# A decoder kernel on 8 cores: first attention in two halves, one vector/weight rounding per loop unit, one root on GpSimd

## Chip, cores and metric

The program runs on one Trainium2 chip, on all 8 cores at once. Each core computes 128 of the 1024 output rows (2 sequences of 512 tokens, 128 rows for each core). The metric is the device time of the slowest core in microseconds, as a median of runs.

## The reference, cut to what matters

The function is a decoder of two layers, each with an attention, a cross-attention and a mixture of experts, with a layernorm behind every step:

```
x = _layernorm(x + _L0_attn_ref(x, ...))
x = _layernorm(x + _L0_xattn_ref(x, ctx_768, ..., mask))
x = _layernorm(x + _L0_ffn_ref(x, ...))      # shared + top 2 of 8 experts, gelu
x = _layernorm(x + _L1_attn_ref(x, ...))     # delta-rule recurrence
x = _layernorm(x + _L1_xattn_ref(x, ctx_768, ctx_768, ...))
x = _layernorm(x + _L1_ffn_ref(x, ...))      # shared + top 2 of 8 experts, silu
```

The first attention mixes, for each token, the same token of the two sequences: in its reference the first axis of x (length 2) is the sequence axis of the attention. So its softmax has two values and is written as a tanh. The cross-attention has 16 heads of 64 over 77 context rows:

```
q = xn @ Wq
kv = context @ Wkv
dots = where(mask, einsum('bhnd,bhmd->bhnm', q, k) * scale, -inf)
attn = softmax(dots)
out = einsum('bhnm,bhmd->bhnd', attn, v)
return out.reshape(...) @ Wo + bo
```

## The kernel before, in words

Each engine has one instruction stream written by hand, and semaphores join them. There is no scheduler: an engine runs its instructions in the order of its block, and a wait holds up all that is written behind it on that engine. The 512 tokens of a core's sequence lie as HT = 4 tiles of 128.

**Stage A, the first attention (to about 24 us).** VectorE (DVE) norms x and the other sequence's x (`apply`, L901), TensorE (PE) turns both (`turn`, L1422), ScalarE (ACT) takes them out of PSUM with gain and bias (L523). PE makes the queries (L1439), the keys and values of the difference (L1443, L1444), the sum over each head (L1447) and the values (L1448), each as one product over all 512 tokens. DVE and ACT work between them on all 512 tokens at a time (L1040, L1046, L1048; L555, L558, L560). PE projects (L1458), DVE adds (L1055) and norms (`norm_twice`, L922 to L923, then `inv_sqrt`, eight small linked instructions, then `apply`, L901, into z and then res).

**Folding the cross-attention's weights.** Keys from the context (L1453), turned query weights (L1466), values from the context (L1475), folded keys (L1483, 16 products), and "output values", the context's values times the output weights (L1497, `b_out_values`, 17 products in three groups). ACT takes each out of PSUM (L567, L573, L579, L587, L594). `B_FOLD` numbers these steps for the semaphores b_fold_ps and b_fold.

**Stage B, the attention loop (25 to 59 us).** Eight units u of 8 heads and 128 tokens. In step i PE makes the scores of unit i (`b_scores`: mask L1521 and product L1524, two banks), turns the probabilities of unit i - 3 (L1532), and after each second unit projects (L1573). DVE takes the maximum of unit i (L1082), the sum and the reciprocal of unit i - 1 (L1088, L1089), and copies turned probabilities (L1078). ACT makes the exponentials of unit i - 1 (`b_exp`, L605, 8 instructions) and copies turned probabilities (L619). GpSimd (POOL) weighs the probabilities of a unit (L439). PE's scores of unit u wait for the exponentials of unit u - 2, as they use the same two banks.

Beside the loop, the expert weights are rounded to f16: ACT makes the high part (`high_c`, L529), DVE the low part (`split_c`, L1064, two inputs in SBUF), five of them placed by the table `BESIDE`. `keep_warm` (L1428) issues matmuls with no use but PE's activity; the table W has their counts.

**Stage C, the experts (63 to 113 us)** follows with PE full. Behind it DVE norms twice again and PE turns z for the recurrence (`turn(G)`, L1422), which ACT takes out (L523). ACT in that place rounds three weights of the last stage first (L535 and L542, three pairs). POOL clears four rooms there (L453 to L457) behind a wait for the experts' last sum.

All loads are issued by SyncE (SP) in one list at the start: x, x_oth, ident, cols, wa, head8, ctxT, wxkv, rows0, wxq, mask, wxo, then the expert weights.

## Time and profile before

| what | us |
|---|---|
| median of 3 runs | 196.96 (196.73 to 197.39) |
| the profiled execution, its own time | 195.66 |
| its span, first to last instruction of the slowest core | 193.7 (all cores 193.1 to 193.7) |

The span is one execution seen by the profiler on its slowest core. Busy time of an engine is the sum of its instructions; the chain that ended last is followed back from the last instruction, so its shares say what set the end.

### The profile page before, as it was taken

The page shows a single profiled execution, that of the slowest core. Times are in us where ns is not written, and L with a number is a line of the kernel's source. Part 1 is how long each engine was busy: PE and PEld are TensorE (multiplying, and loading weights), DVE is VectorE, ACT ScalarE, POOL GpSimd, SP SyncE. Part 2 cuts the span into 40 slices and gives each one's busy share as a digit, 9 for nine tenths or more (in the row PEclk, how much of TensorE's full clock was granted, in tenths as well). Part 3 has the DMA queues.
Part 4 walks back from the last instruction along what each step waited for, and adds up shares of the span by engine and source line. Part 5 has one row for each costly group of instructions (what it writes and reads, how often), then busy time and mean ns, then how long its engine had stood idle before and what let it go on. Part 6 is the DMA issues. An engine that isn't in the chain of part 4 may idle for free.

```text
span 193.7 us, 5390 instructions; the slowest of 8 cores (193.1 to 193.7 us)
## 1 busy us (share of the span) xinstructions
PE 177.9 (92%) x2192; PEld 127.3 (66%) x2192; DVE 138.6 (72%) x396; ACT 132.9 (69%) x296; POOL 52.8 (27%) x53
## 2 busy tenths in 40 slices
PE   7999999899967999999999998999999998899890
PEld 2348886578754577667777864675986544559790
DVE  1935967888595588999999998899422355448973
ACT  3126879998942899998999998776444863415550
POOL 6400002333322000000050030320898445023461
PEclk9999999999999999999999999999999999999999
DMA  5989999804003000303059510000000000000000
GB/s 118 224 160 323 331 344 340 216 15 122 0 11 110 3 0 12 113 5 122 2 129 262 151 74 0 3 5 0 3 7 3 3 0 0 3 2 3 0 5 14
DMA packets 7376, 15.69 MB, mean 81 GB/s; under 512 B 1955, under 2 KB 4235, under 8 KB 7256
## 3 DMA queue, kind: packets, MB, share of 16 engines
q1 hardware_dynamic: 7352, 15.35, 27.3%
q8 instruction: 17, 0.28, 0.6%
q14 instruction: 7, 0.06, 0.1%
HBM read 15.28 MB, written 0.07 MB: 79 GB/s over the span
## 4 chain that ended last, share of the span: by engine, by line
PE 64%; DVE 21%; ACT 6%; issue 4%; POOL 3%; POOLq 0%; DVEq 0%; ACTq 0%
PE ps L1637 12%; PE ps L1626 12%; PE ps L1428 7%; PE ps L1753 5%; ACT arena L605 3%; PE ps L1524 2%; PE ps L1422 2%; PE ps L1497 2%; PE ps L1573 2%; DVE hid L1290 2%; PE ps L2005 2%; PE ps L1830 2%; POOL rt L433 2%; DVE cwf L1064 1%; DVE sm L1088 1%
## 5 line engine op out<-in xcount | busy, mean ns | idle before, releaser
L1428 PE MATMUL ps<-warm 128*128 128x512 f16 (+1 forms) x143 | 35.5, 389 | 1.2 <-DVE warm L1021 1.2
L1637 PEld LDWEIGHTS ps<-cwf,arena 128*128 128x128 f16 x432 | 24.8, 98 | 1.9
L433 POOL TENSOR_TENSOR rt<-rt,minus_half 128x1 f32<-128x1 f32 (+3 forms) x11 | 10.0, 905 | 58.1 <-DVE rt L1156 37.3
L1637 PE MATMUL ps<-cwf,arena 128*128 128x128 f16 x432 | 25.4, 219 | 0.0
L652 ACT ACTIVATE hid<-ps,fb 128x512 f32<-128x512 f32 x36 | 24.0, 689 | 2.0 <-PE ps L1626 1.8
L1140 DVE SCALAR_TENSOR_TENSOR arena<-hid,arena 128x512 f16<-128x512 f32 x36 | 23.1, 686 | 2.9 <-ACT arena L657 2.9
L1626 PE MATMUL ps<-arena,cwf 128*128 128x512 f16 x108 | 24.8, 379 | 0.0
L1428 PEld LDWEIGHTS ps<-warm 128*128 128x128 f16 x143 | 14.1, 103 | 15.1 <-issue 2.6
L657 ACT ACTIVATE arena<-hid 128x512 f16<-128x512 f32 x36 | 21.8, 637 | 0.0
L439 POOL TENSOR_TENSOR arena<-arena,sm 128x616 f32<-128x616 f32 (+1 forms) x8 | 9.5, 1187 | 37.9 <-DVE sm L1089 37.9
L1626 PEld LDWEIGHTS ps<-arena,cwf 128*128 128x128 f16 x108 | 10.3, 99 | 11.2 <-ACT arena L635 0.2
L605 ACT ACTIVATE arena<-ps,sm 128x77 f32<-128x77 f32 x64 | 15.0, 395 | 0.0
L495 POOL TENSOR_TENSOR arena<-arena 128x1152 f16<-128x1152 f32 x5 | 11.7, 2364 | 3.4 <-ACT arena L542 3.4
L2005 PE MATMUL ps<-hid,arena 128*128 128x128 f16 x162 | 10.5, 219 | 0.9 <-DVE hid L1396 0.9
L1573 PE MATMUL ps<-arena 128*128 128x128 f32 (+1 forms) x80 | 10.4, 279 | 0.5 <-DVE arena L1078 0.5
L1130 DVE SCALAR_TENSOR_TENSOR pre<-ps,comb,pre 128x128 f32<-128x128 f32 x36 | 10.6, 342 | 0.4 <-PE ps L2019 0.2
L1573 PEld LDWEIGHTS ps<-arena 128*128 128x128 f32 (+1 forms) x80 | 9.6, 191 | 1.7 <-DVE arena L1078 1.4
L1524 PE MATMUL ps<-arena,xT 128*128 128x308 f32 x32 | 10.6, 421 | 0.0
L535 ACT ACTIVATE arena<-arena 128x1152 f16<-128x1152 f32 x9 | 10.4, 1156 | 0.0
L2005 PEld LDWEIGHTS ps<-hid,arena 128*128 128x128 f16 x162 | 9.4, 98 | 1.5 <-DVE hid L1396 1.2
L1082 DVE TENSOR_REDUCE sm<-ps 128x8 f32<-128x616 f32 x8 | 6.4, 795 | 4.9 <-PE ps L1524 4.9
L1335 DVE TENSOR_TENSOR arena<-ps,arena 128x64 f32<-128x64 f32 x14 | 3.1, 224 | 9.3 <-PE ps L1830 9.3
(297 smaller groups left out, 352.5 us busy)
## 6 DMA issues: line engine op xcount, KB each, us to landing
arena<-in_fw SPq DMA_DIRECT2D x9, 576.0 KB, 4.5
arena<-in_cw SPq DMA_DIRECT2D x5, 512.0 KB, 18.1
hid<-in_cw SPq DMA_DIRECT2D x4, 512.0 KB, 11.9
wx<-in_wxkv SPq DMA_DIRECT2D x1, 768.0 KB, 7.4
tabs<-in_tabs SPq DMA_DIRECT2D x1, 764.0 KB, 17.5
wx<-in_wxq SPq DMA_DIRECT2D x1, 512.0 KB, 10.2
wx<-in_wxo SPq DMA_DIRECT2D x1, 512.0 KB, 11.0
rows<-in_rows SPq DMA_DIRECT2D x1, 452.0 KB, 15.6
```

Of the source, the lines that this page charges most:

```text
L433: nc.gpsimd.tensor_tensor(y, v, minus_half[0:rows, 0:1].to_broadcast([rows, n]), ALU.pow).then_inc(s("v_root"), 1)
L495: nc.gpsimd.tensor_tensor(fw[:, 1, e, :], f_stage[:, e % FSLOTS, :], fw[:, 0, e, :], ALU.subtract).then_inc(s("f_split_pool"), 1)
L605: ins = nc.scalar.activation(unit(u)[:, j, :], score_ps(u)[:, j // UC, j % UC, :], ACT.Exp, bias=per_head(u, B_MAX)[:, j:j + 1])
L652: nc.scalar.activation(hid[:, g % 2, c, :], ps[:, c, :], ACT.Gelu_apprx_tanh, bias=fb1[:, g, c:c + 1], scale=1.0 / (XS * WS)).then_inc(s(" ...
L657: nc.scalar.activation(hp[:, g % 2, 0, c - 1, :], hid[:, g % 2, c - 1, :], ACT.Copy, scale=HS).then_inc(s("c_high"), 1)
L1140: nc.vector.scalar_tensor_tensor(hp[:, g % 2, 1, c, :], hid[:, g % 2, c, :], HS, hp[:, g % 2, 0, c, :], ALU.mult, ALU.subtract).then_inc(s ...
L1428: mm(ps[:, bank, at:at + w], warm[:, 0:128], warm[:, 0:w], start=start, stop=True, skip_group_check=not start)
L1524: ins = mm(ps[:, bank, 0:UC * CTX], xT[:, 128 * t:128 * t + 128], b_z[:, o:o + UC * CTX], start=False, stop=True, skip_group_check=True)
L1573: ins = mm(ps[:, Y_BANK[t], 0:128], b_pT[0:w, k, :], b_vo[0:w, k, :], start=(k == 0), stop=(k == XK - 1))
L1626: ins = mm(ps[:, c, :], cw[:, p, g, 128 * c:128 * c + 128], xs[:, q, :], start=(i == 0), stop=(i == 2))
L1637: ins = mm(out, hp[:, g % 2, p, c, 128 * t:128 * t + 128], cw[:, q, g, F0 + D * c:F0 + D * c + D], start=(first and i == 0), stop=(c == C0 ...
L2005: ins = mm(ps[:, 2 + 2 * (g % 2) + up, P * c:P * c + P], fw[:, p, g, o:o + P], f_xs[:, q, :], start=(i == 0 and c == 0), stop=(i == 2), sk ...
```

## The change

It has these parts.

1. **Stage A in halves.** Every step of the first attention between the first norm and the projection is done for tokens 0 to 255 and for 256 to 511 apart (`A_HALVES`), in banks of their own. The add and the statistics behind it too; the mean, the root and the norm stay whole. The cast of the mask moves from before the add to between the two results of the norm.
2. **Order of PE's folding work.** One group of context keys stands between the two projections. One of the two groups of context values stands behind `turn(X)`. The output values of group 0 leave the place before the first scores: the three groups stand in steps 1, 2 and 3 of the loop, and four warm matmuls of step 2 go.
3. **ACT and DVE beside the loop.** ACT rounds one weight before the loop (not two), and one in each of the steps 1 to 8; one group of output values is taken out in each of the steps 1 to 3. `BESIDE` moves DVE's low parts from steps 0, 1, 3, 4, 5 to steps 0, 2, 3, 5, 6.
4. **Behind the experts.** The four roots that z needs are made by POOL, the four that res needs by DVE's `inv_sqrt` on 4 values. z is written after five of the eight linked instructions. POOL no longer waits for the experts' last sum before it clears its first two rooms, and its root stands before the clearing of the room in hid (1024 elements).
5. **Loads.** wa is issued before cols. Three pairs share a semaphore: ident and cols, ctxT and wxkv, mask and wxo; who needs one waits for both.
6. **Warm matmuls**: 17 for 19 at the start, 2 for 3 at each of two places in stage A.

```diff
-W = (19, 2, 4, 5, 3, 18, 4, 1, 19, 3, 3, 12, 8, 3, 17, 3, 0, 5, 2, 0, 3, 2, 4, 3, 3, 6)
+W = (17, 2, 4, 5, 3, 18, 4, 1, 19, 3, 3, 12, 8, 3, 17, 3, 0, 5, 2, 0, 3, 2, 4, 2, 2, 6)
...
                  ("ident", ident[:, :], a["ident"]),
+                 ("wa", wa[:, :, :], a["wa"]),
                  ("cols", cols[:, :], a["cols"]),
-                 ("wa", wa[:, :, :], a["wa"]),
...
+        TOGETHER = {"ident": ("ident", "cols"), "cols": ("ident", "cols"), "ctxT": ("ctxT", "wxkv"),
+                    "wxkv": ("ctxT", "wxkv"), "mask": ("mask", "wxo"), "wxo": ("mask", "wxo")}
...
+        A_HALVES = [(h, slice(2 * P * h, 2 * P * h + 2 * P), range(2 * h, 2 * h + 2), 4 * h) for h in range(2)]
...
             root(1, K_SQ, K_ROOT, CTX)
-            pool.wait_ge(s("c_acc"), NE - 1 + HT)
             nc.gpsimd.memset(inv_x[:, :], 0.0).then_inc(s("d_zero"), 1)
             pool.wait_ge(s("d_zero"), 1)
             nc.gpsimd.memset(inv_x[:, 0:HB * CH:CH + 1], 1.0).then_inc(s("d_zero"), 1)
+            root(HT, rt[:, 0, HT:2 * HT], rt[:, 2, HT:2 * HT])
             nc.gpsimd.memset(d_L, 0.0)
...
+            for h, q, _, b in A_HALVES:
+                a_out(h, q, b, "a_own_ps", xT, "a_own", scale=col("a_g"), bias=col("a_b"))
+            for h, q, _, b in A_HALVES:
+                a_out(h, q, b + 1, "a_q_ps", a_q, "a_q", bias=col("a_bq"))
+                a_out(h, q, b + 2, "a_diff_ps", a_xdT, "a_diff", scale=col("a_g"))
+            for h, q, _, b in A_HALVES:
+                a_out(h, q, b + 1, "a_gap", a_th, "a_th", ACT.Tanh, scale=0.5 * 8.0 ** -0.5)
+                a_out(h, q, b + 2, "a_v_ps", a_v, "a_v", bias=col("a_bv"))
...
+            b_values(0)
             for g in range(4):
                 b_keys(g)
...
             turn(X, "x_g", "x_b")
-            b_out_values(0)
-            for e in range(2):
-                high_c(e)
+            b_values(1)
+            high_c(0)
...
                     b_exp(i - 1)
-                if i == 1:
-                    for g in (1, 2):
-                        b_out_values(g)
-                if 1 <= i < NE - 1:
-                    high_c(i + 1)
+                if 1 <= i <= 3:
+                    b_out_values(i - 1)
+                if 1 <= i < NE:
+                    high_c(i)
...
+            a_half(0, A_HALVES[0][1], 0)
             need(dve, "rows0")
-            nc.vector.scalar_tensor_tensor(pre[:, :, :], res[:, :, :], 2.0, rowb("a_bo", HT), ALU.mult, ALU.add)
...
+            link(nc.vector.scalar_tensor_tensor(pre[:, :, :], res[:, :, :], 2.0, rowb("a_bo", HT), ALU.mult, ALU.add))
+            a_half(1, A_HALVES[1][1], 4)
+            for h, q, (t0, t1), b in A_HALVES:
+                dve.wait_ge(s("a_y"), h + 1)
+                nc.vector.tensor_tensor(pre[:, t0:t0 + 2, :], ps[:, b + 3, 0:2 * P].rearrange("p (t d) -> p t d", t=2),
+                                        pre[:, t0:t0 + 2, :], ALU.add).then_inc(s("a_yadd"), 1)
+                dve.wait_ge(s("a_yadd"), h + 1)
+                ins = stats(pre, t0, t0 + 2)
...
-            BESIDE = {0: 0, 1: 1, 3: 2, 4: 3, 5: 4}
+            BESIDE = {0: 0, 2: 1, 3: 2, 5: 3, 6: 4}
...
+            def turned_set(y):
+
+                dve.wait_ge(s("v_root"), roots[0])
+                apply(pre, z, y, tell=True)
...
-            norm_twice(pre, res, z, known=True)
+            v, w, y = (rt[:, k, 0:2 * HT] for k in range(3))
+            nc.vector.tensor_scalar(v[:, HT:2 * HT], bn2[:, 0:HT, 1], 1.0 + EPS, EPS * EPS, ALU.mult, ALU.add).then_inc(
+                s("v_ready"), 1)
+            roots[0] += 1
+            link(nc.vector.tensor_scalar(v[:, 0:HT], bn2[:, 0:HT, 1], EPS, None, ALU.add))
+            inv_sqrt(v[:, 0:HT], y[:, 0:HT], w[:, 0:HT], lambda: turned_set(y[:, HT:2 * HT]))
+            link(apply(pre, res, y))
...
+            a_mm(wa[:, 1, :], a_xdT, 0, "a_diff", 3, "a_kd_ps")
+            a_mm(wa[:, 2, :], a_xdT, 0, "a_diff", 0, "a_vd_ps")
+            a_mm(wa[:, 1, :], a_xdT, 1, "a_diff", 7, "a_kd_ps")
+            a_mm(tab("head8"), a_prod, 0, "a_prod", 1, "a_gap")
+            a_mm(wa[:, 2, :], xT, 0, "a_own", 2, "a_v_ps")
+            a_mm(wa[:, 2, :], a_xdT, 1, "a_diff", 4, "a_vd_ps")
+            a_mm(tab("head8"), a_prod, 1, "a_prod", 5, "a_gap")
+            a_mm(wa[:, 2, :], xT, 1, "a_own", 6, "a_v_ps")
...
+            a_project(0)
+            b_from_context(0, 0, 0)
+            a_project(1)
+            b_from_context(1, 0, 1)
...
+            b_from_context(0, XI, 4)
+            pe.wait_ge(s("a_yadd"), 2)
...
             turn(X, z)
-            need(pe, "wxo")
-            pe.wait_ge(s("b_fold"), B_FOLD["z"] + 4)
-            b_out_values(0)
+            b_from_context(1, XI, 7)
...
-                if i == 1:
-                    for g in (1, 2):
-                        b_out_values(g)
-                elif i < LAG:
-                    keep_warm(W[22], 6)
+                if i <= 3:
+                    b_out_values(i - 1)
```

**PE, from the first attention's projection to the first scores.** Before (L1458 projects, L1466 turns the query weights, L1475 makes context values, L1483 folded keys, L1422 turns z, L1497 output values, L1521 and L1524 are the first scores):

```order
L1453 MATMUL ps<-ctxT,wx 128x77 x8
L1458 MATMUL ps<-wa,arena 128x128 x4
L1466 MATMUL ps<-ident,wx 128x128 x8
L1475 MATMUL ps<-ctxT,wx 128x77 x8
L1483 MATMUL ps<-arena 128x77 x16
L1422 MATMUL ps<-ident,z 128x128 x4
L1497 MATMUL ps<-wx,arena 128x128 x7
L1521 MATMUL ps<-mask_b,ident_b 128x308
```

And in the changed kernel (L1506 projects, L1513 is all work from the context, L1526 turns the query weights, L1535 folds the keys, L1459 turns z):

```order
L1506 MATMUL ps<-wa,arena 128x128 x2
L1513 MATMUL ps<-ctxT,wx 128x77 x4
L1506 MATMUL ps<-wa,arena 128x128 x2
L1513 MATMUL ps<-ctxT,wx 128x77 x4
L1526 MATMUL ps<-ident,wx 128x128 x8
L1513 MATMUL ps<-ctxT,wx 128x77 x4
L1535 MATMUL ps<-arena 128x77 x16
L1459 MATMUL ps<-ident,z 128x128 x4
L1513 MATMUL ps<-ctxT,wx 128x77 x4
L1566 MATMUL ps<-mask_b,ident_b 128x308
```

The eight context keys that stood before the projection now stand behind its first half, four of the context values come after the turn of z, and the seven output values before the first scores are gone from here.

**ACT, from the take-out of x to the third unit's exponentials.** Before (L594 takes out output values, L529 rounds a weight, L605 are exponentials of a unit, L619 takes out turned probabilities):

```order
L523 ACTIVATE xT<-ps,cols 128x512
L594 ACTIVATE arena<-ps 128x512
L529 ACTIVATE cwf<-hid 128x1024 x2
L605 ACTIVATE arena<-ps,sm 128x77 x8
L594 ACTIVATE arena<-ps 128x512
L594 ACTIVATE arena<-ps 128x256
L529 ACTIVATE cwf<-hid 128x1024
L605 ACTIVATE arena<-ps,sm 128x77 x8
L529 ACTIVATE cwf<-hid 128x1024
L619 ACTIVATE arena<-ps 128x512
L605 ACTIVATE arena<-ps,sm 128x77 x8
```

In the changed kernel (L530, L606, L536, L618, L631 in the same roles, L591 takes out context values):

```order
L530 ACTIVATE xT<-ps,cols 128x512
L591 ACTIVATE arena<-ps 64x4x77 x2
L536 ACTIVATE cwf<-hid 128x1024
L618 ACTIVATE arena<-ps,sm 128x77 x8
L606 ACTIVATE arena<-ps 128x512
L536 ACTIVATE cwf<-hid 128x1024
L618 ACTIVATE arena<-ps,sm 128x77 x8
L606 ACTIVATE arena<-ps 128x512
L536 ACTIVATE cwf<-hid 128x1024
L631 ACTIVATE arena<-ps 128x512
L618 ACTIVATE arena<-ps,sm 128x77 x8
L606 ACTIVATE arena<-ps 128x256
```

Between the take-out of x and the first exponentials there is now one rounding and half of the context values for two roundings and an output value; between each two units' exponentials there is one output value and one rounding.

**POOL behind the experts.** Before (L433 is a root, L453 to L457 clear rooms):

```order
L433 TENSOR_TENSOR rt<-rt,minus_half 77x1
L453 MEMSET wx 128x512
L455 MEMSET wx 128x16
L456 MEMSET hid 128x1024
L457 MEMSET cwf 128x48
```

In the changed kernel (L440 is a root):

```order
L440 TENSOR_TENSOR rt<-rt,minus_half 77x1
L459 MEMSET wx 128x512
L461 MEMSET wx 128x16
L440 TENSOR_TENSOR rt<-rt,minus_half 128x4
L463 MEMSET hid 128x1024
L464 MEMSET cwf 128x48
```

A root of four values stands between the clearings now, and the long clearing comes directly behind it.

## Rows read from the trace of the kernel before

**Rows 1.** The profile's page: its span, and the shares of the chain that ended last.

```profile
span 193.7 us, 5390 instructions; the slowest of 8 cores (193.1 to 193.7 us)
PE 64%; DVE 21%; ACT 6%; issue 4%; POOL 3%; POOLq 0%; DVEq 0%; ACTq 0%
```

**Rows 2.** Busy time, clock and DMA of a stretch (us, busy by engine, PEclk, DMA share, GB/s).

```profile
15.70:25.60 9.90, 9.90 (x99) 9.38 (x98) 8.27 (x33) 7.43 (x16) 0.00 (x0) 1.00 1.01 331
```

**Rows 3.** The chain in order of time: start, us, engine, output, line, count.

```profile
15.82 1.74 PE ps L1453 x16
21.18 1.94 PE ps L1483 x32
24.03 1.77 PE ps L1497 x14
```

**Rows 4.** DVE in order of time, stage A (start, us, engine, line, operation).

```profile
16.65 0.69 DVE L1048 SCALAR_TENSOR_TENSOR arena<-arena 128x512 f32<-128x512 f32 x1 [0.33 <-ACT arena L560]
20.64 0.17 DVE L922 TENSOR_SCALAR rt<-bn 128x4 f32<-128x4 f32 x1
22.53 1.11 DVE L901 TENSOR_SCALAR z<-pre,bn,rt 128x128 f32<-128x128 f32 x4
```

**Rows 5.** ACT in order of time, from the take-out of x to unit 2.

```profile
24.07 0.78 ACT L523 ACTIVATE xT<-ps,cols 128x512 f32<-128x512 f32 x1 [0.17 <-PE ps L1422]
26.32 1.99 ACT L529 ACTIVATE cwf<-hid 128x1024 f16<-128x1024 f32 x2
28.22 1.82 ACT L605 ACTIVATE arena<-ps,sm 128x77 f32<-128x77 f32 x8
30.00 1.05 ACT L594 ACTIVATE arena<-ps 128x512 f32<-128x512 f32 x2
34.97 1.90 ACT L605 ACTIVATE arena<-ps,sm 128x77 f32<-128x77 f32 x8
```

**Rows 6.** PE in order of time: the first scores of units 0 and 4.

```profile
25.63 0.30 PE L1521 MATMUL ps<-mask_b,ident_b 128*128 128x308 bf16 x1
36.92 0.31 PE L1521 MATMUL ps<-mask_b,ident_b 128*128 128x308 bf16 x1
```

**Rows 7.** Work on 256 columns elsewhere in the kernel, in order of time by engine.

```profile
122.13 0.38 ACT L690 ACTIVATE wx<-ps 128x256 f32<-128x256 f32 x1
121.82 0.42 DVE L1223 COPY wx<-ps 128x256 f32<-128x256 f32 x1
123.95 1.89 PE L1715 MATMUL ps<-wd,xT 128*128 128x256 f32 x8
```

**Rows 8.** DVE, POOL and PE, instructions beside each other, in order of time by engine.

```profile
43.12 1.22 DVE L1064 SCALAR_TENSOR_TENSOR cwf<-arena,cwf 128x1024 f16<-128x1024 f32 x1
54.92 1.72 DVE L1064 SCALAR_TENSOR_TENSOR cwf<-arena,cwf 128x1024 f16<-128x1024 f32 x1
55.62 0.88 PE L1532 MATMUL ps<-ident,arena 128*128 128x128 f32 x6 [1.21 <-POOL arena L439]
99.08 2.74 POOL L433 TENSOR_TENSOR rt<-rt,minus_half 77x1 f32<-77x1 f32 x1 [37.30 <-DVE rt L1156]
```

**Rows 9.** Behind the experts, in order of time by engine.

```profile
115.46 0.53 DVE L922 TENSOR_SCALAR rt<-bn 128x4 f32<-128x4 f32 x1
117.65 1.11 DVE L901 TENSOR_SCALAR z<-pre,bn,rt 128x128 f32<-128x128 f32 x4
117.95 1.17 ACT L542 ACTIVATE arena<-arena 128x1152 f32<-128x1152 f32 x1
119.19 0.78 ACT L523 ACTIVATE xT<-ps,cols 128x512 f32<-128x512 f32 x1
115.03 0.95 POOL L456 MEMSET hid<- 128x1024 f32 x1
7.14 1.04 POOL L433 TENSOR_TENSOR rt<-rt,minus_half 128x4 f32<-128x4 f32 x1 [0.28 <-DVE rt L1030]
```

**Rows 10.** Loads of the first expert weights: tile, issues, KB each, median us to landing.

```profile
hid<-in_cw SPq DMA_DIRECT2D x4, 512.0 KB, 11.9
```

173 lines of the change are left out of this document (83 added, 90 removed).

## The prediction

> **What bounds the kernel now.** I read the page first [rows 1]: the span is 193.7 us, and of the chain that ended last PE holds 64%, DVE 21% and ACT 6%. So the end is set by PE's own work in long stretches and by hand-overs between engines elsewhere. The stretch table for 15.7 to 25.6 us [rows 2] says that PE is busy in all of it (9.90 of 9.90) at a granted clock of 1.00, so at its upper level, 2.4 GHz: from the start of the projection on, work taken out of PE's stream ahead of the first scores moves these scores. The chain in order of time [rows 3] shows what PE does there: 16 instructions for eight context keys (1.74 us), 32 for the folded keys (1.94), 14 for seven output values (1.77). Ahead of that stretch the chain hands over between PE, ACT and DVE, each with 512 columns at a time, up to a_o, ready at 16.65 + 0.69 = 17.34 us [rows 4]. From there two paths run to the first scores at 25.63 [rows 6]: PE's stream, and DVE's add, statistics and root, with z written from 22.53 to 23.64 [rows 4], turned, and taken out by ACT at 24.07 [rows 5]. In the loop all three engines are close to full; ACT orders it at first: roundings 26.32 to 28.31, exponentials of unit 0 from 28.22 [rows 5].
>
> **Part 1, stage A in halves.** Twice the instructions, half the columns. 256 columns cost ACT 0.38 us (512: 0.60 to 0.78), DVE 0.42 (512: 0.69) and PE 1.89 / 4 = 0.47 for a product [rows 5, 7, 4]. Back to back an instruction starts a little before the shown end of the one ahead (28.22 against 26.32 + 1.99 = 28.31 [rows 5]), so that halves cost little more than half in a full queue.
> Followed from x's norm, which is unchanged: first half of x turned at 8.0, of the difference at 9.75 (its DVE work is 0.55 + 0.42 behind the root at 8.2), second half at 10.65; ACT has the second half out at 11.15, where the old kernel had all 512 at 11.75. PE then has eight products of 0.47 with one real hole: keys 0 at 10.95, head sum 0 at 12.3, head sum 1 at 13.65, values 1 done at 14.65. ACT's tanh and values of half 1 end at 15.2. DVE's a_o of half 0 is ready at 14.3 and, behind the residual (0.68) and two operations of 0.42, that of half 1 at 15.9. Before: 17.34. So stage A gives 17.34 - 15.9 = 1.45 us.
>
> **Part 2, PE to the first scores.** Half 0's projection and four context keys stand before half 1's projection, at 14.55 to 15.9, in time that was a wait. Behind a_o of half 1, PE's stream is: two projections 0.45, four keys 0.87, eight turns 0.87, four values 0.87 and the folded keys 1.95 (half of 1.74 each; 1.94 [rows 3]), in all 5.0, so 20.95 us. It was: projection 1.0, turns 0.87, eight values 1.74, folded keys 1.94, turn of z 0.91, output values 1.77, in all 8.2 behind 17.4.
> DVE's path: add and statistics of both halves end at 17.55; mean, root and z as before (from there to z 2.3 us: 22.53 less 20.23, where the aggregation stood 0.41 before the row at 20.64 [rows 4]) give z at 19.9 to 21.0, turned by 21.4. ACT's path: context keys, turned weights, four values (0.87), the four folded keys (0.41 each, the last two from 21.0) and so x out from 21.8 to 22.5. ACT is the last by 0.35. The mask's cast (0.72) lies between z and res on DVE and is done by 21.7, under ACT.
> First scores at 22.6 against 25.63 [rows 6]: **-3.0 us**. Four values behind `turn(X)` (0.87) lie in the wait for x; if ACT were not late they would cost up to 0.35.
>
> **Parts 2 and 3 in the loop.** Does the loop keep it? Removed ahead of the first exponentials: an output value and one rounding on ACT (0.5 + 1.0 [rows 5]); added: half the context values (0.87). Unit 0's exponentials then wait for the maximum, which ends at 24.7, and end at 26.5; before, 28.22 + 1.82 = 30.04. In steps 1 to 3 ACT has an output value (0.5, 0.5, 0.4) and a rounding (0.95) each between exponentials of 1.73: units 1 and 2 end at 30.2 and 33.9. PE meanwhile makes 7, 7 and 3 output values (1.77, 1.77, 0.75) where it made 10 and four warm matmuls; it has room, as scores 3 and 4 wait for exponentials 1 and 2. Scores of unit 4: 33.95 against 36.92 [rows 6], and the old exponentials that released them ended at 34.97 + 1.90 = 36.87 [rows 5]. So **-2.95 at step 4**. The ninth rounding now comes in step 8, behind the last exponentials, where ACT waits. DVE's low part in step 6 (1.13 pitch) delays the weighing of unit 5 by about 1.1 and PE's turn of it by 0.9; PE's wait of 1.21 on POOL before the last turn [rows 8] covers that; without it, the 0.9 would be paid. Bounds for the loop: 0 (all kept) and 1.5 given back (one rounding, 0.95, and one output value, 0.5, each on ACT's path between exponentials 2 and 3).
>
> **A lock in the loop.** The low part of a weight takes 1.22 us alone and 1.72 where it starts while POOL weighs a unit: the weighing had ended by 55.62, where PE's turn could start on it, and the 1.72 ends 1.02 behind that, about one undisturbed length [rows 8]. POOL's one-value root at 99.08 took 2.74 us where four values take 1.04 [rows 8, 9]. By my hand count the low parts in steps 2, 3 and 5 start 0.1 to 0.6 us behind the end of a weighing, so I charge nothing, with 1.2 as the far end.
> The Trainium skill, SBUF — State Buffer, Who interferes with whom, says that a DVE instruction with two SBUF inputs and a GpSimd instruction that reads SBUF block each other for a whole instruction, whoever starts second; these rows agree, and by that rule a shift of half a microsecond in the new order would cost up to one weighing, 1.2 us, on one step.
>
> **Part 4, one root on POOL.** z's chain begins at 115.46. POOL's four roots take 1.04 [rows 9] instead of DVE's two first instructions and eight linked ones (to 117.65), so z could begin at 116.75, 0.9 earlier. But ACT is what takes the turned z out, and it rounds until 117.95 + 1.17 = 119.12, where its take-out starts at 119.19 [rows 9]. So the gain is at most 0.07. And the long clearing (0.95) now stands right behind the root: at 115.46 the row of 0.53 us ends where the clearing of 115.03 ends, so DVE waited for it. If z's instructions wait again, z ends at 118.8, as before. **0**, between -0.07 and +0.15. res comes later by the same token, 0.1 to 0.2 under ACT's work.
>
> **Parts 5 and 6.** wa ahead of cols changes nothing that is waited for: both had landed before z was turned. Two fewer warm matmuls end before z is ready. The first expert weight, issued at 7 and 11.9 later in the median [rows 10], is there by 21, and it is wanted at 23.3. **0.**
>
> **Sum.** -3.0 from the first scores, 0 in the loop, 0 behind the experts. Against the profiled execution's span 193.7 gives 190.7, and its time 195.66 gives 192.7; that execution was 1.3 below the median of 196.96. Applied to the median, 193.96; I say **193.9**, as ACT's half take-outs may be a little shorter than I counted. Its own range is 193.3 to 194.6.
>
> **Rivals.**
> *The loop gives a part back* (0.2): a low part meets a weighing (up to 1.2), or ACT's extra work lies on the chain (up to 1.5). For: the loop has three full engines. Against: PE had waits of 0.5 to 1.2 in it. 194.7 to 195.4.
> *Halving buys little in stage A* (0.1): if each of the some ten hand-overs of a half costs the gain of its columns (0.3 us), stage A gives 0 and only PE's shorter stream counts. The stream's end is then 17.4 + 5.0 = 22.4, ACT 24.0: 195.4.
> *More than forecast* (0.05): DVE's freed step 4 or the early z behind the experts counts too: 192.9.
> *No change* (0.05): something in absolute time, such as wxq or the expert weights on a full queue, holds the first scores to within 0.5 of the old place.
> *Slower* (0.05): PE's clock. Eight warm matmuls go, and halves leave more short waits between 8 and 14 us. In the stretch table the clock was 1.00 at PE full; at the lower level, 1.2 GHz, each us of PE work takes two. Beyond 3.0 us of work at the lower level, out of the 14 between 8 and 22, the kernel is slower: with 5 us, 198.9.
> The Trainium skill, TensorE: Matmul & The Clock Gate, HAM oscillation, says that the clock falls back once PE has sat idle, which speaks against shorter fillers and more gaps; the one stretch shown here stood at 1.00.
>
> **From the cases to the numbers.** Forecast 0.55. The range 193.0 to 195.3 holds it, nearly all of the first rival and part of the second, about 0.8. Faster by over 0.3%, which is about what a measurement of this kernel can tell: 0.90. Same 0.05, slower 0.05.
>
> **What would show it.** In the changed profile: a_o of half 1 ends near 15.9; first scores near 22.6, with ACT's take-out of x just ahead; scores of unit 4 near 34.0; the start of the expert stage 3.0 to 3.2 earlier; ACT's take-out behind the experts directly behind its rounding, with z ready earlier or not; clock 1.00 throughout. Wrong would be: a low part of 1.7 to 2.4 us or a weighing of over 2 in the loop, scores of unit 4 after 35, or a clock of 0.5 before 22 us.

## The result, and the profile after

The changed kernel takes **195.01 us** in the median of 4 runs (193.85 to 195.71); the kernel before took 197.18 beside it (196.73 to 198.5, 4 runs). The ratio is 0.9869, 95% interval 0.9826 to 0.9912: 2.6 us faster by the ratio, between 1.7 and 3.4. The forecast was 193.9, range 193.0 to 195.3. In some executions of any of these kernels the cores of one die or of both show a lower granted clock and the time is longer; the ratios leave such runs out.

The first lines of the changed kernel's page, and the shares of the chain that ended last:

```profile
span 193.8 us, 5410 instructions; the slowest of 8 cores (191.5 to 193.8 us)
PE 53%; DVE 18%; ACT 15%; issue 5%; DMA 3%; POOL 2%; SPq 1%; POOLq 0%; ACTq 0%; DVEq 0%
```

Beside [rows 1] two things are new. The eight cores lie 2.3 us apart, where they lay within 0.6. And the chain now holds a transfer and 5% of "issue". All rows of after are of core 0 of this execution, which is its slowest; its own time was 195.71. So most of what follows is also given over all eight cores.

The stretch of [rows 2] again (same columns), and then PE, ACT and DVE at the places of [rows 4 to 6], in order of time:

```profile
15.70:25.60 9.90, 9.84 (x94) 8.77 (x93) 8.75 (x36) 7.89 (x18) 0.00 (x0) 1.00 0.95 309
```

```profile
9.49 0.66 PE L1476 MATMUL ps<-ident,z 128*128 128x128 f32 x4 [2.32 <-DMA cols<-in_cols]
...
17.00 0.43 DVE L1061 SCALAR_TENSOR_TENSOR arena<-arena 128x256 f32<-128x256 f32 x1
...
20.70 2.01 PE L1535 MATMUL ps<-arena 64*128 64x77 f32 x32
...
21.52 1.12 DVE L912 TENSOR_SCALAR z<-pre,bn,rt 128x128 f32<-128x128 f32 x4
...
23.38 0.78 ACT L530 ACTIVATE xT<-ps,cols 128x512 f32<-128x512 f32 x1
...
24.21 0.31 PE L1566 MATMUL ps<-mask_b,ident_b 128*128 128x308 bf16 x1
```

Everything is in the order that was forecast (a_o of half 1, folded keys, z, take-out by ACT, first scores), and everything is late by the first row: PE waits 2.32 us for cols before the first turn of z. The chain in order of time says the same:

```profile
2.79 6.66 DMA cols<-in_cols
9.45 0.04 issue
9.49 0.45 PE ps L1476 x2
```

Cols lands 6.7 us after its issue. PE's first turn waits for cols on six of the eight cores. It comes at 7.9 to 9.6 us; before, it came at 7.2 to 8.1. On the slowest core of the kernel before, core 2, it stood so:

```profile
7.46 1.01 PE L1422 MATMUL ps<-ident,z 128*128 128x128 f32 x4
```

The loop, from ACT's exponentials of unit 0 to the scores of unit 4, is as it was drawn: 24.21 to 35.55 is 11.34 us, where [rows 6] have 11.29.

```profile
26.63 1.83 ACT L618 ACTIVATE arena<-ps,sm 128x77 f32<-128x77 f32 x8 [0.50 <-DVE sm L1108]
...
30.03 1.83 ACT L618 ACTIVATE arena<-ps,sm 128x77 f32<-128x77 f32 x8
...
35.55 0.31 PE L1566 MATMUL ps<-mask_b,ident_b 128*128 128x308 bf16 x1 [0.41 <-ACT arena L618]
```

Behind the experts, the rows that answer to [rows 9]:

```profile
114.35 1.02 POOL L440 TENSOR_TENSOR rt<-rt,minus_half 128x4 f32<-128x4 f32 x1 [13.25 <-DVE rt L1240]
...
115.32 0.95 POOL L463 MEMSET hid<- 128x1024 f32 x1
...
115.48 1.52 DVE L912 TENSOR_SCALAR z<-pre,bn,rt 128x128 f32<-128x128 f32 x4
...
116.59 1.16 ACT L549 ACTIVATE arena<-arena 128x1152 f32<-128x1152 f32 x1
...
117.66 0.76 ACT L530 ACTIVATE xT<-ps,cols 128x512 f32<-128x512 f32 x1
```

z starts while the long clearing runs and takes 1.52 us, not 1.11; ACT takes it out right behind its rounding, as before. The granted clock is 1.00 in this core's start and loop; on core 6 it is 0.66 from 125 to 130 us, on core 5 of the second execution too.

Two things stand in this profile that nothing in the forecast speaks of. In the recurrence PE waits for nothing shown, and in the last stage DVE waits 0.29 us behind its own instruction:

```profile
150.90 0.31 PE L1862 MATMUL ps<-arena,wx 32*32 32x64 f32 x7 [0.94 <-issue]
```

```profile
181.82 0.17 DVE L980 TENSOR_TENSOR comb<-sm 128x8 f32<-128x8 f32 x1
182.28 0.56 DVE L1433 SCALAR_TENSOR_TENSOR hid<-ps,hid 128x384 f32<-128x384 f32 x1 [0.29 <-DVE comb L980]
```

The account, as means over the eight cores of two profiled executions of each kernel (the second ones come from the runs e11_before_again and e10_again below):

| stretch | before | after | forecast |
|---|---|---|---|
| start to the first turn of z | 7.63, 7.63 | 8.67, 8.31 | 0 |
| to the first scores | 18.06, 17.99 | 14.84, 14.81 | -3.0 |
| to the first expert product | 37.41, 37.41 | 37.46, 37.46 | 0 |
| to the take-out of z behind the experts | 56.18, 56.18 | 56.00, 56.00 | 0 |
| to the recurrence | 14.79, 14.97 | 14.97, 14.97 | 0 |
| to the next norm | 23.79, 23.99 | 24.36, 23.88 | 0 |
| to the end | 35.60, 35.62 | 36.00, 35.99 | 0 |

Two rows are worth tests: the first turn, 0.7 to 1.0 late, and the last stretch, 0.4 longer. The stretch to the next norm, which holds PE's idle time of the row at 150.90, differs more from core to core than between the kernels: 23.70 to 25.29 us in the first execution of the changed kernel. Core 0 has 25.24 there, and that and its late first turn make it the slowest.

### The profile page after: what moved, and what is told of

Read it like the earlier page. It is cut to its first block, busy times and chain, and to the rows that moved or that the text cites. A ratio compares the mean times of both kernels' runs of the same rounds, so it can differ in the third digit from the quotient of the medians.

```text
span 193.8 us, 5410 instructions; the slowest of 8 cores (191.5 to 193.8 us)
## 1 busy us (share of the span) xinstructions
PE 175.3 (90%) x2194; PEld 128.2 (66%) x2194; DVE 139.7 (72%) x401; ACT 133.6 (69%) x301; POOL 53.8 (28%) x54
## 4 chain that ended last, share of the span: by engine, by line
PE 53%; DVE 18%; ACT 15%; issue 5%; DMA 3%; POOL 2%; SPq 1%; POOLq 0%; ACTq 0%; DVEq 0%
PE ps L1671 11%; PE ps L1682 10%; PE ps L1798 5%; PE ps L1465 4%; ACT arena L618 4%; DMA cols<-in_cols 3%; PE ps L1482 2%; PE ps L1569 2%; PE ps L1620 2%; ACT arena L549 2%; DVE hid L1327 2%; PE ps L2050 2%; ACT arena L542 2%; PE ps L1875 2%; POOL rt L440 2%
## 5 line engine op out<-in xcount | busy, mean ns | idle before, releaser
L1465 PE MATMUL ps<-warm 128*128 128x512 f16 (+1 forms) x135 | 33.8, 392 | 1.2 <-DVE warm L1031 1.2
L440 POOL TENSOR_TENSOR rt<-rt,minus_half 128x1 f32<-128x1 f32 (+3 forms) x12 | 11.0, 916 | 72.3 <-DVE rt L1182 37.3
L1465 PEld LDWEIGHTS ps<-warm 128*128 128x128 f16 x135 | 13.3, 103 | 14.3 <-issue 2.8
L618 ACT ACTIVATE arena<-ps,sm 128x77 f32<-128x77 f32 x64 | 15.0, 399 | 0.5 <-DVE sm L1108 0.5
L516 POOL TENSOR_TENSOR hid<-hid 128x384 f16<-128x384 f32 x8 | 7.2, 915 | 9.1 <-ACT hid L825 9.1
```

Of the source, the lines that this page charges most:

```text
L440: nc.gpsimd.tensor_tensor(y, v, minus_half[0:rows, 0:1].to_broadcast([rows, n]), ALU.pow).then_inc(s("v_root"), 1)
L618: ins = nc.scalar.activation(unit(u)[:, j, :], score_ps(u)[:, j // UC, j % UC, :], ACT.Exp, bias=per_head(u, B_MAX)[:, j:j + 1])
L1465: mm(ps[:, bank, at:at + w], warm[:, 0:128], warm[:, 0:w], start=start, stop=True, skip_group_check=not start)
```

## The experiments

In each, "time" is the median, and the ratio is to the kernel before on the same chip. Where two kernels are compared in us "by the ratios", it is the difference of the ratios times 197 us. "Changed" is the changed kernel. "Turn to scores" is from the first turn of z to the first scores.

### The loads

**e1_loads.** The old loads in the changed kernel:

```diff
-                 ("wa", wa[:, :, :], a["wa"]),
                  ("cols", cols[:, :], a["cols"]),
+                 ("wa", wa[:, :, :], a["wa"]),
...
-        TOGETHER = {"ident": ("ident", "cols"), "cols": ("ident", "cols"), "ctxT": ("ctxT", "wxkv"),
+        TOGETHER = {"ctxT": ("ctxT", "wxkv"),
```

> The changed kernel, with cols issued ahead of wa again and ident and cols each on a semaphore of its own; all else as changed. Theory L (the new order and the shared semaphore hold up the first turn): the first turn of z starts at 7.5 to 8.1 us on every core as before the change, with nothing of DMA in front of it, first scores at 22.2 to 22.8, and the kernel is 0.7 to 1.5 us faster than the changed one (195.0), so 193.5 to 194.3, ratio to before 0.981 to 0.985. Rival R1 (the late start was the loads of those executions, whatever the order): first turn 8.0 to 9.5 as in the changed kernel, same time. Rival R2 (wa then comes late instead): first turn early, but the query product waits for wa and the first scores stay near 23.5.

Time 194.46 (193.75 to 196.19), ratio 0.9873 (0.9822 to 0.9924): no gain that can be told. The first turn is back at 7.2 to 8.4 and waits for no transfer, but turn to scores is 15.4, not 14.7 (14.8 in the mean). The first scores come at 23.18 in the mean of the cores; the changed kernel has 23.51 and 23.12 in its two executions. Theory L is right on the turn and wrong on its worth. R2 shows on one core: on core 0 the first query product waits 0.79 us for wa. The reason is the turn of half 1's difference. In every halved kernel with no other wait, the first scores follow it by 12.3 us (12.31 to 12.37 on all eight cores of the changed kernel). It needs DVE's subtraction, and with early loads it starts 0.05 us behind that. In the changed kernel it starts 0.05 to 1.91 us behind it (mean 0.60; 0.46 in the second execution). By this count late cols cost 0.4 to 0.55 us in the mean of the cores and up to 1.9 on one, and not the whole delay of the first turn. This run does not confirm it in the time, as rows0 then comes late. Core 5 shows in its row what was late next:

```profile
15.36 0.69 DVE L1066 SCALAR_TENSOR_TENSOR pre<-res,rows 128x512 f32<-128x512 f32 x1 [0.84 <-DMA rows<-in_rows]
```

**e2_own.** The new order, with ident and cols each on its own semaphore (only the second piece of the diff above).

> The changed kernel with the new order of loads (wa ahead of cols), but ident and cols each on a semaphore of its own. Theory L split in two. If the order makes cols land late (5 to 7 us after issue), the first turn starts early (7.5 to 8.1 us), but ScalarE's first take-out waits for cols until 9 to 9.5 on the late cores, so that only 0 to 0.3 us is won against the changed kernel. If the sharing alone is at fault, the first scores come at 22.2 to 22.8, as with the old loads.

Time 194.57, ratio 0.9886 (0.9839 to 0.9934). PE turns early (7.4 to 8.0) on all cores, and ACT now waits for cols, core 4 longest:

```profile
9.20 0.56 ACT L562 ACTIVATE xT<-ps,cols 128x256 f32<-128x256 f32 x1 [6.97 <-DMA cols<-in_cols]
```

So it is the order that makes cols late, and the shared semaphore only moves the wait. In the mean of the cores half 1's turn starts 0.34 us behind DVE's subtraction, so 0.3 us are lost there.

**e3_before_loads.** The kernel before with the new order and ident and cols on one semaphore.

> The kernel before, with wa ahead of cols and ident and cols on one semaphore, and nothing else of the change. Theory L: 0.5 to 1.5 us slower than before (ratio 1.003 to 1.008), with the first turn at 8 to 9.5 us behind cols. Rival R1: no difference (ratio 0.998 to 1.002), first turn at 7.5 to 8.1.

Time 197.79 (12 runs), ratio 1.005 (1.0017 to 1.0082): 1.0 us slower by the ratio, as theory L has it; first turn at 8.2 to 9.3. The first scores are at 26.41 in the mean of the cores, against 25.69 and 25.62: with whole tiles most of the delay (0.96 at the first turn) reaches them.

**e8_rows.** Old loads, and rows0 issued ahead of ctxT and wxkv.

> The changed kernel with cols ahead of wa, own semaphores, and the two bias rows (rows0) issued ahead of ctxT and wxkv. With the old loads alone one core waited 0.84 us for rows0 at the residual, which stands ahead of half 1 now, and another 0.22. Theory (rows0 is what is late next): no wait for rows at the residual, the latest first scores of the eight cores at 23.1 to 23.7 us instead of 23.75 to 24.3, and 0.3 to 0.8 us faster than the changed kernel in the median. Rival (the difference's turn, which waits for VectorE, binds as soon as cols does not): no rows wait, but 15.36 us from turn to scores on most cores and first scores as with the old loads (22.5 to 23.7), time within 0.3 us of that run (194.5). Rival (ctxT or wxkv now comes late): TensorE waits for them near 15 us and it is slower.

Time 195.41 (12 runs), ratio 0.9904 (0.9866 to 0.9943), not faster. The third reading holds. There is no wait for rows0; PE waits for wxkv instead, 0.76 to 1.43 us on three cores, longest on core 4:

```profile
15.77 0.46 PE L1506 MATMUL ps<-wa,arena 128*128 128x128 f32 x2 [1.43 <-DMA wx<-in_wxkv]
```

The DMA share from 11 us on is 0.99 to 1.07 on this core: the queue is full, and an order only chooses who waits. Core 4 loses more than the wait: from 17 to 21 us its granted clock is 0.64 and 0.51, and turn to scores takes 18.42 us.

**e9_residual.** Old loads, and the residual, which needs rows0, behind half 1's last two operations.

```diff
             a_half(0, A_HALVES[0][1], 0)
+            a_half(1, A_HALVES[1][1], 4)
             need(dve, "rows0")
             link(nc.vector.scalar_tensor_tensor(pre[:, :, :], res[:, :, :], 2.0, rowb("a_bo", HT), ALU.mult, ALU.add))
-            a_half(1, A_HALVES[1][1], 4)
```

> The changed kernel with the old loads (cols ahead of wa, ident and cols each on a semaphore of its own, rows0 behind wxkv), and the residual, which needs rows0 and takes 0.68 us, behind the last two operations of half 1 instead of ahead of them. Theory (VectorE reached half 1 late by the residual and by its wait for rows0, and TensorE's second projection with it): no wait for rows0, the second projection 0.3 us earlier against the first turn, 0.2 to 1.2 us earlier on the cores where rows0 came late, latest first scores of the eight cores at 22.9 to 23.5, and 0.3 to 1.0 us faster than the changed kernel, 194.0 to 194.7. Rival (the adds and statistics behind it only move, and z comes as late as before): second projection earlier, first scores not, same time as the changed kernel. Rival (transfers of the start set it): a wait for wa or wxkv in its place.

Time **193.61** (193.09 to 196.38), ratio **0.9838** (0.9811 to 0.9865), the best kernel of the study; the changed kernel beside it had 0.9885 (0.9855 to 0.9915, e10_again), so 0.9 us by the ratios, and of the runs behind these ratios each of this kernel (193.09 to 193.64) is faster than each of the changed one (193.83 to 195.35). The theory is only half right. No core waits for rows0 and the latest first scores are at 23.14. But, in the cores' rows, the second projection is 0.05 us earlier against the turned difference, not 0.3; z comes 0.45 later; and the first scores 12.5 us behind that turn, not 12.3. The gain is that a late rows0 costs nothing, plus early cols, plus 0.26 us of the last stage (see e12_one_more).

### The parts

**e5_whole.** The changed kernel with stage A on 512 tokens again.

```diff
-        A_HALVES = [(h, slice(2 * P * h, 2 * P * h + 2 * P), range(2 * h, 2 * h + 2), 4 * h) for h in range(2)]
+        A_HALVES = [(0, slice(0, 4 * P), range(0, 4), 0)]
...
-            a_project(0)
-            b_from_context(0, 0, 0)
-            a_project(1)
-            b_from_context(1, 0, 1)
+            b_from_context(0, 0, 6)
+            b_from_context(1, 0, 7)
+            a_project(0)
```

> The changed kernel with stage A on all 512 tokens at a time again, as before the change; the order of the folding work, the loop and the rest as changed (the eight context keys stand ahead of the one projection). The prediction's account: halving is worth 1.45 us of the 3.0, the shorter stream of TensorE the rest, so from the first turn of z to the first scores it takes 16.2 to 16.7 us (changed kernel 14.7, before 18.2), and the kernel is 1.0 to 1.8 us slower than the changed one. Rival (halving buys little, the order of the folding work is all): 14.7 to 15.2 from turn to scores, time within 0.4 us of the changed kernel. Rival (the order of the folding work is worth nothing without halves, as z is late either way): 17.5 to 18.2.

Time 198.07 (13 runs), ratio 1.0029 (1.0003 to 1.0055): by the ratios 2.8 to 3.2 us slower than the changed kernel, beyond what was expected. Turn to scores is 17.2 on five cores, at a clock of 1.00 there, and 17.9 to 18.3 on the three others, which have part of it at the lower clock. That is below the third case and above the first. So halving is worth 17.2 - 14.7 = **2.5 us**, and the rest of the way to the kernel before 18.1 - 17.2 = **0.9**. Not all of that is the order of the folding work: e3_before_loads, whose cols come late as they do here, takes 17.8 on all cores, and against it the order gives 0.6. The other 0.2 to 0.3 comes with a late first turn, which waits less behind it: the kernel before itself takes 17.76 where its first turn is at 8.05, and 18.17 where it is at 7.46. Core 5, in order of time (its first turn is at 8.28), says where:

```profile
17.27 0.69 DVE L1061 SCALAR_TENSOR_TENSOR arena<-arena 128x512 f32<-128x512 f32 x1 [0.27 <-ACT arena L562]
...
23.13 1.11 DVE L912 TENSOR_SCALAR z<-pre,bn,rt 128x128 f32<-128x128 f32 x4
...
25.50 0.31 PE L1560 MATMUL ps<-mask_b,ident_b 128*128 128x308 bf16 x1
```

Turn to a_o is 9.68 (in halves 17.43 - 9.49 = 7.94): 1.74. From a_o to z 5.17 (in halves 21.52 - 17.43 = 4.09): another 1.08, as projection, add and statistics of half 0 run ahead. From z to the scores 2.37 (in halves 2.69): 0.32 is given back, as ACT still takes out folded keys. Together 2.5. This kernel also loses time elsewhere: the granted clock falls on four cores, on cores 0 and 7 between 9 and 17 us and on cores 5 and 6 between 20 and 35 (core 6 has 0.85 from 17 to 40), and core 7 waits 5.02 us for cols. So its time is no measure of the halves alone; the rows are.

**e7_loop.** The changed kernel with the side work of the loop as before.

```diff
-            BESIDE = {0: 0, 2: 1, 3: 2, 5: 3, 6: 4}
+            BESIDE = {0: 0, 1: 1, 3: 2, 4: 3, 5: 4}
...
             high_c(0)
+            high_c(1)
...
-                if 1 <= i <= 3:
-                    b_out_values(i - 1)
-                if 1 <= i < NE:
-                    high_c(i)
+                if i == 1:
+                    for g in range(3):
+                        b_out_values(g)
+                if 1 <= i < NE - 1:
+                    high_c(i + 1)
```

> The changed kernel with the loop's side work as before: two roundings ahead of the loop, one in each of the steps 1 to 6, all three groups of output values in step 1, the low parts in steps 0, 1, 3, 4 and 5. The account (ScalarE orders the first steps, and the earlier first scores are kept because its side work moved behind unit 0's exponentials): exponentials of unit 0 about 1.0 us later against the first scores, scores of unit 4 0.9 to 1.5 us later behind the first scores (12.2 to 12.8, changed 11.3), and the same loss at the first expert product (38.3 to 38.9 behind the first scores, changed 37.45); 1 to 1.4 us slower than the changed kernel. Rival (the loop has room, and any order gives it back to the experts): 37.4 to 37.6 behind the first scores, time within 0.3 us.

Time 196.11 (12 runs), ratio 0.9957 (0.9926 to 0.9988): 1.4 to 1.7 us slower than the changed kernel by the ratios (0.9885 and 0.9869), at the far end of what was expected or beyond. First scores to first expert product: 38.98 us (changed 37.46). On core 0 (first scores at 23.32):

```profile
24.18 2.00 ACT L536 ACTIVATE cwf<-hid 128x1024 f16<-128x1024 f32 x2
26.20 1.83 ACT L618 ACTIVATE arena<-ps,sm 128x77 f32<-128x77 f32 x8
...
29.25 1.05 ACT L606 ACTIVATE arena<-ps 128x512 f32<-128x512 f32 x2 [0.73 <-PE ps L1549]
30.20 1.05 ACT L536 ACTIVATE cwf<-hid 128x1024 f16<-128x1024 f32 x1
31.15 1.82 ACT L618 ACTIVATE arena<-ps,sm 128x77 f32<-128x77 f32 x8
...
36.18 0.31 PE L1568 MATMUL ps<-mask_b,ident_b 128*128 128x308 bf16 x1
```

Scores of unit 4 come 12.86 behind the first scores (changed 11.34). Unit 0's exponentials begin 0.46 later against the first scores, the rest is in step 1, where three output values stand ahead of unit 1's exponentials, ACT waits 0.73 us for PE, and these begin 7.83 behind the first scores (changed 30.03 - 24.21 = 5.82). So without the new order of the loop 1.5 of the 3 us would be given back. The run changes ACT's, PE's and DVE's side work together; the rows put the loss on ACT.

**e6_roots.** The changed kernel with all eight roots behind the experts on DVE, and POOL's clearings behind the experts' last sum.

```diff
+            pool.wait_ge(s("c_acc"), NE - 1 + HT)
...
-            root(HT, rt[:, 0, HT:2 * HT], rt[:, 2, HT:2 * HT])
...
-            inv_sqrt(v[:, 0:HT], y[:, 0:HT], w[:, 0:HT], lambda: turned_set(y[:, HT:2 * HT]))
-            link(apply(pre, res, y))
+            norm_twice(pre, res, z)
```

> The changed kernel with all eight roots behind the experts on VectorE again and GpSimd's clearings behind the experts' last sum again. The account (ScalarE's roundings are last in this place, so one root on GpSimd moves nothing that is waited for): from the first expert product to the take-out of the turned z 56.0 to 56.2 us as in both kernels, time within 0.3 us of the changed kernel (195.0). Rival (z's earlier end is on the path): 0.5 to 0.9 us slower. Rival (the clearing beside z costs): 0.1 to 0.4 faster.

Time 194.94, ratio 0.987 (0.9831 to 0.9909): the same. First expert product to take-out 56.18, changed 56.00. On core 2 of this kernel z begins 54.63 us behind the first expert product, on core 0 of the changed kernel 53.82, and ACT makes 0.18 of the 0.81. "The same" is also a sum of two differences: the last stage, from the next norm to the end, takes 35.62 us here and 36.0 in the changed kernel, for the reason told under e12_one_more.

```profile
114.99 1.11 DVE L912 TENSOR_SCALAR z<-pre,bn,rt 128x128 f32<-128x128 f32 x4
...
116.53 0.78 ACT L530 ACTIVATE xT<-ps,cols 128x512 f32<-128x512 f32 x1
```

### PE's "issue" and DVE's 0.29 us

**e4_pad.** Eight matmuls more in PE's stream, the same columns.

```diff
-            keep_warm(W[0], 7)
+            keep_warm(W[0] - 8, 7)
+            keep_warm(16, 7, 2 * P)
```

> The changed kernel with 8 of the 17 warm matmuls of 512 columns at the start written as 16 of 256: the same columns, 8 matmuls more in TensorE's stream ahead of everything. Theory F (the 0.94 us in the recurrence in which TensorE waited for nothing shown is its instruction supply, and its place in the stream decides how much of it is seen): the idle time of 0.04 to 0.94 us in front of the seven products at 150.9 moves by 8 matmuls, and its size changes by 0.3 us or more on the cores that had 0.67 to 0.94; the time changes by -0.9 to +0.5. Rival (it comes from other engines or transfers at that time): idle time at the same product with the same spread over the cores, and the same time as the changed kernel.

Time 195.97 (12 runs), ratio 0.9951 (0.9918 to 0.9985): slower than the changed kernel by 1.3 to 1.6 us in the ratios, more than was expected. The idle time did move, as theory F has it: in front of twelve products of its group, where seven were left.

```profile
148.67 0.37 PE L1863 MATMUL ps<-arena,wx 32*32 32x64 f32 x12 [0.27 <-issue]
```

It was 0.27 on three cores and 0.40 on one here. Counted from the start of PE's stream, it did not move at all (see the last section). The lost time is elsewhere, on core 4 (span 195.1, the others 191.4 to 192.4). First the row, then the stretches behind it, where PEclk is the third figure from the end:

```profile
9.48 0.66 PE L1477 MATMUL ps<-ident,z 128*128 128x128 f32 x4 [2.86 <-DMA cols<-in_cols]
```

```profile
9.00:11.00 2.00, 1.36 (x7) 0.88 (x8) 0.89 (x3) 0.98 (x2) 0.00 (x0) 1.00 0.99 153
11.00:13.00 2.00, 2.00 (x9) 1.55 (x8) 0.00 (x0) 1.18 (x4) 0.00 (x0) 0.56 0.91 141
13.00:15.00 2.00, 2.00 (x7) 1.43 (x6) 0.08 (x1) 0.66 (x2) 0.00 (x0) 0.59 0.89 259
15.00:17.00 2.00, 2.00 (x11) 1.69 (x10) 1.18 (x3) 0.81 (x2) 0.00 (x0) 1.00 0.92 319
```

Behind 2.86 us of idle PE the granted clock was mostly at its lower level (1.2 GHz) from 11 to 15 us, and turn to scores took 16.39 us, 1.67 more than on a core at 1.00. In the executions compared of this kernel 21% of the cores have a mean clock below 0.99, and the slowest core is one of them each time; of e1_loads and e2_own 10 to 12% do. Why this kernel has more such cores is not shown. This is the rival "slower: PE's clock", seen in the start of other kernels: on this core, on core 4 of e8_rows, and on cores 0 and 7 of e5_whole. Core 0 of e5_whole:

```profile
8.58 0.66 PE L1475 MATMUL ps<-ident,z 128*128 128x128 f32 x4 [2.20 <-DMA cols<-in_cols]
```

```profile
11.00:13.00 2.00, 2.00 (x7) 0.93 (x5) 0.00 (x0) 1.00 (x2) 0.00 (x0) 0.50 1.05 286
```

The changed kernel's own idle stretches there reached 2.54 us with the clock at 1.00, so the length of the one wait does not decide it.

**e10_again, e11_before_again.** Both kernels once more, without an edit.

> The changed kernel as it is, once more, on the same chip as the others. Expected 194.7 to 195.4 us and a ratio of 0.987 to 0.991. If the idle 0.94 us of TensorE at 150.9 belongs to this kernel, it stands there again on the same cores; if it is the luck of an execution, other cores have it and in other sizes, at the same instruction.

> The kernel before as it is, once more. Its one profiled execution shows no idle time of TensorE without a cause in the recurrence on any core (at most 0.09 us), and eight cores within 0.6 us. If the change brought these stretches, there are none here again. If they are the luck of an execution, some of the eight cores have 0.2 to 0.7 us of them at the matmuls that showed them in the run with the new loads (in the two recurrence steps near 149 and 153 us).

Changed: 194.12 (193.83 to 195.35), ratio 0.9885 (0.9855 to 0.9915): the ratio is in the expected range, the time 0.6 below it. Before: 196.65, ratio 1.0 (0.9977 to 1.0023). Core 4 of the changed kernel, and then core 0 of the kernel before:

```profile
148.41 0.31 PE L1862 MATMUL ps<-arena,wx 32*32 32x64 f32 x7 [0.64 <-issue]
```

```profile
151.81 0.30 PE L1817 MATMUL ps<-arena,wx 32*32 32x64 f32 x5 [0.36 <-issue]
```

The place is fixed in the stream and the size is not (the last section counts it). The changed kernel had 0.94, 0.94, 0.40, 0.27 and 0.67 on five cores first, and 0.64 and 0.18 on two now. The kernel before had none on eight cores, 0.36 on one now, and 0.36 to 0.64 on six in e3_before_loads, whose stream is as long as its own. So the idle time belongs to both, and the change is not shown to have brought it.

**e12_one_more.** One DVE instruction more, where DVE waits for x.

```diff
-            nc.vector.memset(warm[:, :], 0.0).then_inc(s("warm"), 1)
+            nc.vector.memset(warm[:, 0:256], 0.0)
+            nc.vector.memset(warm[:, 256:512], 0.0).then_inc(s("warm"), 1)
```

> The changed kernel with one instruction more near the start of VectorE's stream, where VectorE waits for x: the clearing of the warm operand is written as two halves. In the last stage 0.26 us pass on all eight cores between two of VectorE's instructions, the one that places the experts' weights and the multiplication behind it, in each of the six kernels run here whose stream has as many instructions ahead of that place as the changed kernel, and 0 in the seven others, among them one with one instruction less there and one with one more. Theory (the place in VectorE's stream decides): the distance between the starts of the two is 0.20 us and not 0.46 on all eight cores, and from the next norm's statistics in the last layer to the end it takes 35.6 to 35.75 us and not 36.0. Rival (it is what the instructions ahead of it do): 0.46 again. In the time it is 0.26 us, below what five rounds can tell; same as the changed kernel within 0.5 us.

Time 194.7, ratio 0.9873 (0.9837 to 0.991), the same within what can be told. The rows of core 0:

```profile
179.87 0.17 DVE L980 TENSOR_TENSOR comb<-sm 128x8 f32<-128x8 f32 x1
180.07 0.56 DVE L1434 SCALAR_TENSOR_TENSOR hid<-ps,hid 128x384 f32<-128x384 f32 x1
```

0.20 us from start to start on all eight cores, where the changed kernel has 0.46 on all eight, in both executions. The theory holds: the place in the stream decides, and not what the instructions ahead of it do. (The expectation miscounts: six kernels, the changed one among them, have the instruction at that place and show the 0.26; those without it are five, the kernel before, e3, e5, e6 and e9, and none shows it. e9_residual only reorders DVE's instructions, but its profile counts 5411 instructions where the changed kernel's counts 5410.) To the end it takes 35.72 instead of 36.0.

## Why the prediction was right, and where not

- **The time** lies in the range, and 1.1 us above the value. **Its base** was fair: 193.96 was the median less 3.0. That it lies in the range is in part luck: a term put at nothing cost up to 1.0 us, and the last stage 0.4.
- **Part 1 and 2, -3.0 at the first scores.** From the first turn it is -3.2, and a_o of half 1, the order of the last steps and ACT as the last by a little all stand as drawn. The split was wrong: halves 1.45 forecast, 2.5 measured; the rest 1.55 forecast, 0.9 measured (e5_whole), of it 0.6 by the order of the folding work. I counted halves only up to a_o, and gave PE's shorter stream the credit for what projection, add and statistics gain by halves behind it.
- **Parts 2 and 3 in the loop, all kept.** Right: 37.46 against 37.41, unit 4's scores 11.34 behind the first (forecast 33.95 - 22.6 = 11.35), and e7_loop shows what it would have given back: 1.5 us, the far end of the bounds. In the loop one low part took 1.72 us (at 53.55, while POOL weighed), as one did before; the five that the table places took 1.22 each.
- **A lock in the loop, nothing charged.** Right: but for the low part that was long before, too, none was seen in the loop. Behind the experts z took 1.52 us beside the clearing, and 1.11 without it in e6_roots. Its first of four instructions took 0.95 where one takes 0.33, and ended 0.16 us behind the clearing. The Trainium skill, SBUF — State Buffer, Who interferes with whom, has GpSimd and DVE share a pair of SBUF ports under an exclusive lock; the two rows of z agree, 0.41 us between them.
- **Part 4, 0 behind the experts.** Right in its reason (ACT's rounding is last), 0.18 against at most 0.07 in size. The 0.07 went by the rounding's shown end; the take-out now starts 0.09 ahead of that end (116.59 + 1.16 = 117.75, against 117.66), and the two make 0.16.
- **Parts 5 and 6, 0: this is the step that failed.** I argued that both tables had landed before z was turned. That was true of cols in the old order on most cores (on core 2 at 2.31 + 4.0 = 6.3, turn at 7.46), and not of wa on all (core 3: 2.8 + 5.9 = 8.7, turn at 8.06). In the new one cols lands 5.1 to 6.7 us after its issue (before 3.9 to 5.0), and PE, which had not needed cols, now waits for it through ident's semaphore. The first turn is 0.7 to 1.0 us later; 0.4 to 0.55 of it reaches the first scores in the mean of the cores by the count under e1_loads, and more on single cores (up to 1.9); the slowest core sets the time. On the kernel before the same edit costs 1.0 us (e3_before_loads).
- **Not foreseen: +0.4 in the last stage.** 0.26 of it is one instruction's place in DVE's stream (e12_one_more); the rest, 0.1, stays open (e6_roots does not have it, e12_one_more and e9_residual do).
- **The rivals.** None of the five decided. The one on the clock is real: it took 1.1 to 1.7 us from single cores of e4_pad and e5_whole in the start, in waits like those of the changed kernel.

How 3.0 became 2.3 to 2.6: -3.2 (turn to scores), +0.7 to +1.0 (first turn), +0.05, -0.18, +0.4, in sum -2.2 to -1.9 in the mean of the cores. The two stretches from the take-out to the next norm add +0.75 in the first pair of profiled executions and -0.1 in the second, so these pairs differ by 1.2 and 2.4 us; that part is chance of the execution, and no forecast of mine had it. The ratios of both comparisons, 0.9869 and 0.9885, are -2.6 and -2.3 us.

## What to carry to other kernels

A reordered load is not free because everything "had landed": a small table behind a large one on a full queue lands as late as the large one, and a shared semaphore hands that wait to an engine that never read it. When a stage is cut in halves, count the halves through to the stage's last consumer, and look at which transfer the earlier work will now meet (here rows0 and, with rows0 ahead of it, wxkv). Where the end of a stage is set by a handful of short linked instructions, look once more at the profile after any edit ahead of it, even one that adds a single instruction.

## What the runs showed of the hardware

- One instruction more or less ahead on DVE's stream moved 0.26 us in or out of the last stage, on 8 of 8 cores each time. The trace also has transfers named instruction: 17 and 8 in the whole span of the changed kernel's core 0.

```profile
q8 instruction: 17, 0.28, 0.6%
q14 instruction: 8, 0.07, 0.1%
```

The Trainium skill, Runtime: NRT & Kernel Launch, Instruction fetch mechanics, says that instruction memory is refilled in 16 KiB blocks and that crossing a boundary is mostly hidden. DVE's 0.26 and PE's 0 to 0.94 us agree with a boundary that is not hidden, and the single records of the trace bear it out:

- *DVE's place.* Of DVE's records, waits for semaphores counted, 441 stand ahead of the row L980 on every core of the six kernels that show the 0.26, 442 in e12_one_more and e9_residual, 440 in e6_roots, 432 in e5_whole, 430 in the kernel before and e3_before_loads. In e6_roots the delay is not gone: record 444 of the stream is there the wait behind the product, and it starts 0.35 us behind the product's start (in e12_one_more the same wait, record 446, 0.02), under the product's 0.56, where it costs nothing. In the changed kernel the delayed product is record 444. A transfer of 8 KB named instruction starts 0.65 to 0.67 us behind it on all eight cores.
- *PE's place.* The idle time stands in front of record 1790 of PE's weight loads and waits in every kernel, e4_pad and e5_whole too, where that is another instruction. On the 112 cores of the 14 executions this record starts 1.27 to 1.99 us behind the landing of a 16 KB instruction transfer, never sooner. Where over 0.45 us pass between it and the record ahead, that one had ended 0.4 to 1.1 us behind the landing; where none pass, 1.3 to 2.0.

So the place in the stream is shown, and so is that the size of PE's idle time goes with the landing of its instructions. That the transfer is the cause is argued from these rows; no run moves a transfer alone.

- The same order of loads gave landings of cols from 5.1 to 6.7 us after issue over the eight cores of one execution, and one of 9.2 us in e5_whole, whose order is the same. With the queue full, the start differs by core and by execution by more than most edits are worth.
